# The loads of the scan's B and C rows move from SyncE's queue to ScalarE's

### What does this kernel compute?

```python
xn = _layernorm(x)                                  # x: 4 x 1024 x 512
# Mamba: 512 channels, 16 states
deltaA  = exp(einsum('bld,dn->lbdn', delta, A))
deltaBu = einsum('bld,bln->lbdn', delta * u, Bm)
h = dA * h + dBu                                    # scan over the 1024 tokens of a batch row
y = einsum('bdn,bn->bd', h, c) + u * D
mamba = (y * silu(r)) @ W_out + xs
# experts: 8, top 2, hidden 1792
h = silu(ragged_dot(x_sorted, w1)) * ragged_dot(x_sorted, w3)
moe = combine(ragged_dot(h, w2), topk_w)
return x + mamba + moe
```

### Which lines change?

Both B/C loads of a scan step, and the two at the start of the stage, are issued by ScalarE. The load of `bc0` stands between ScalarE's work on chunk 4 (behind the split of the new chunk, where there is one) and its rounding of the hidden tile; that of `bc1` at the end of the step's body. In each place ScalarE waits for the same count of the scan as SyncE did. SyncE's body has the weights alone, in one call for chunks 0 to 5 instead of three. The two loads at the start come first in ScalarE's work of this stage, where SyncE had them behind the first three chunks.

```diff
 # SyncE
-            def bc_load(m, i):
 ...
             def body(k, scan, final, plain):
                 weights(k, [NF - 1])
-                if scan is None:
-                    weights(k + 1, range(NF - 1))
-                    return
-                row, r, j = scan
-                at = (row * (GROUP - 1) + j) * NS + NS
-                for chunks, i in (((0, 1, 2), 0), ((3, 4), 1), ((5,), None)):
-                    if i is not None:
-                        weights(k + 1, chunks)
-                        eng.wait_ge(scan_step, at + done["q", i, 0])
-                        bc_load(row * NST + j * 2 + 2 + i, i)
-                    else:
-                        weights(k + 1, chunks)
+                weights(k + 1, range(NF - 1))
 ...
                 chunk(e0, 0, f)
-                if f == 2:
-                    for i in range(2):
-                        bc_load(i, i)
             all_steps(eng, body)
-            for i in range(2):
-                eng.wait_ge(bc_in[i], 16 * (ROWS * NST // 2 + 1))
 # ScalarE
+            def bc_load(m, i):
+                eng.dma_start(bc[i][:, :, :].rearrange("p s n -> p (s n)"),
+                              bcast(d["bc"][ds(m, 1), :, :].rearrange("o s n -> o (s n)"), [P, 2 * SEQ])).then_inc(bc_in[i], 16)
+
+            def next_bc(scan, i):
+                row, r, j = scan
+                eng.wait_ge(scan_step, (row * (GROUP - 1) + j) * NS + NS + done["q", i, 0])
+                eng.sem_inc(act_sync, 1)
+                bc_load(row * NST + j * 2 + 2 + i, i)
 ...
                         if scan is not None and f in WHEN:
                             decay(scan, *WHEN[f])
+                        if scan is not None and f == 4:
+                            next_bc(scan, 0)
                         if f < NF:
                             hidden_hi(k, f)
 ...
                 with eng.Else():
                     work(False)
+                if scan is not None:
+                    next_bc(scan, 1)
                 if plain:
                     outputs(k)
 
+            for i in range(2):
+                bc_load(i, i)
             eng.activation(warm[:, :], t.A[:, 0:1], ACT.Exp)
 ...
             all_steps(eng, body, between=lambda: outputs(ROWS * GROUP - 1))
+            for i in range(2):
+                eng.wait_ge(bc_in[i], 16 * (ROWS * NST // 2 + 1))
```

More of the change, by code:

```diff
@@ L830, in weights @@
                         eng.sem_inc(raw_in[f], 48)
-            def bc_load(m, i):
-                eng.dma_start(bc[i][:, :, :].rearrange("p s n -> p (s n)"),
-                              bcast(d["bc"][ds(m, 1), :, :].rearrange("o s n -> o (s n)"), [P, 2 * SEQ])).then_inc(bc_in[i], 16)
             def body(k, scan, final, plain):
                 weights(k, [NF - 1])
-                if scan is None:
-                    weights(k + 1, range(NF - 1))
-                    return
-                row, r, j = scan
-                at = (row * (GROUP - 1) + j) * NS + NS
-                for chunks, i in (((0, 1, 2), 0), ((3, 4), 1), ((5,), None)):
-                    if i is not None:
-                        weights(k + 1, chunks)
-                        eng.wait_ge(scan_step, at + done["q", i, 0])
-                        bc_load(row * NST + j * 2 + 2 + i, i)
-                    else:
-                        weights(k + 1, chunks)
+                weights(k + 1, range(NF - 1))
             e0 = meta(eng, 0, 0, E - 1)
```

### What did one profiled run look like?

How to read it: one execution, slowest core, us unless ns; L and a number is a source line. 1 busy time by engine, 2 the same in 40 slices (tenths; PEclk the granted TensorE clock), 3 DMA queues, 4 the chain that set the end, 5 groups by cost and what they waited for, 6 DMA issues and landing times. The chain is left out here.

```text
span 3503.3 us, 63003 instructions
## 1 busy us (share of the span) xinstructions
PE 3100.9 (89%) x18320; PEld 2593.7 (74%) x18321; DVE 2332.4 (67%) x3017; ACT 1124.5 (32%) x1933; POOL 599.5 (17%) x678
## 2 busy tenths in 40 slices
PE   5698989896699989989979999998999899899469
PEld 3274646564598988889879889897989788798435
DVE  4514141423689688778859887986886888698535
ACT  2203030312334344334334343433343443343200
POOL 0240000000112112211211121121122111122234
PEclk8799999998799999999999999999999999999789
DMA  9212121211668777768677786876777677687789
GB/s 337 106 49 96 51 96 45 91 56 58 203 166 216 201 186 214 190 196 219 166 212 200 180 210 183 224 165 201 181 207 198 180 214 174 202 216 170 196 269 324
DMA packets 298851, 617.36 MB, mean 176 GB/s; under 512 B 25044, under 2 KB 173012, under 8 KB 260088
## 3 DMA queue, kind: packets, MB, share of 16 engines
q0 software_dynamic: 59264, 273.83, 33.1%
q1 hardware_dynamic: 226424, 317.39, 27.7%
q10 hardware_dynamic: 13056, 25.17, 1.9%
HBM read 363.49 MB, written 252.80 MB: 176 GB/s over the span
## 5 line engine op out<-in xcount | busy, mean ns | idle before, releaser
L996 PE MATMUL ph<-x_hi,w_hi 128*128 128x256 f32 x3944 | 1144.4, 290 | 136.9 <-DVE w_lo L1200 58.3
L996 PE MATMUL ph<-x_lo,w_hi 128*128 128x256 f32 x3944 | 1129.3, 286 | 0.0
L996 PE MATMUL ph<-x_hi,w_lo 128*128 128x256 f32 x3944 | 1129.1, 286 | 0.0
L996 PEld LDWEIGHTS ph<-x_hi,w_hi 128*128 128x128 f32 x3944 | 768.4, 195 | 180.2 <-issue 91.3
L996 PEld LDWEIGHTS ph<-x_lo,w_hi 128*128 128x128 f32 x3944 | 769.6, 195 | 12.1
L996 PEld LDWEIGHTS ph<-x_hi,w_lo 128*128 128x128 f32 x3944 | 769.2, 195 | 0.0
L1245 DVE TENSOR_TENSOR_SCAN h_states<-dA,h_states 128x1024 f32<-128x1024 f32 x256 | 585.1, 2286 | 8.4
L1010 PE MATMUL po<-w_hi,h_hi 128*128 128x512 f32 x980 | 390.8, 399 | 24.2 <-DVE h_lo L1226 24.2
L1010 PE MATMUL po<-w_lo,h_hi 128*128 128x512 f32 x980 | 388.1, 396 | 0.0
L1010 PE MATMUL po<-w_hi,h_lo 128*128 128x512 f32 x980 | 383.0, 391 | 0.0
L1082 ACT ACTIVATE h_hi<-hidden 128x256 fp32r<-128x256 f32 x490 | 203.0, 414 | 474.7 <-DVE hidden L1221 471.7
(11 more groups left out here) (182 smaller groups left out, 3703.7 us busy)
## 6 DMA issues: line engine op xcount, KB each, us to landing
bc<-bc_d SPq DMA_DIRECT2D x130, 1024.0 KB, 5.2
ud_d<-h_states POOLq DMA_DIRECT2D x128, 1024.0 KB, 9.5
w_raw<-in_w SPq DMA_DIRECT2D x336, 256.0 KB, 5.3
ys_d<-og POOLq DMA_DIRECT2D x72, 512.0 KB, 6.3
xin<-in_x SPq DMA_DIRECT2D x8, 1024.0 KB, 9.2
xn_d<-xno ACTq DMA_DIRECT2D x8, 1024.0 KB, 10.4
xnT_d<-xnT ACTq DMA_DIRECT2D x8, 1024.0 KB, 8.5
xn_b<-xnT_d SPq DMA_DIRECT2D x4, 2048.0 KB, 9.2
```

Of the source, the lines that this page charges most:

```text
L996: last = eng.matmul(ph[RING4[f]][:, n * SLOTS:(n + 1) * SLOTS], w[f][:, at:at + P], x[:, c, :], start=(n == 0 and c == 0 and p == 0), stop ...
```

### What were the times without the change?

| | us |
|---|---|
| median of 3 runs | 3502.57 |
| the profiled execution, its own time | 3504.76 |
| its span | 3503.3 |
| TensorE busy (PE) | 3100.9 (89%) |
| VectorE busy (DVE) | 2332.4 (67%) |
| ScalarE busy (ACT) | 1124.5 (32%) |
| mean granted TensorE clock | 0.953 of full speed |
| VectorE, one scan of 1024 tokens, L1245 | 2.286 |
| VectorE, one p or q, L1241 and L1248 | 2.289 and 2.286 |
| VectorE, one `w_lo` of a chunk, L1200 | 1.757 |
| VectorE, one small operation on a hidden tile, L1216 | 0.411 |
| ScalarE, one exponential of the scan, L1095 | 1.143 |
| B/C load, 1 MB, x130, from issue to landing, median | 5.2 |
| weight load, 256 KB, x336, from issue to landing, median | 5.3 |

### What was predicted before the run?

TensorE nearly always busy, but VectorE binds steps where new weights come in. 1.5 us plus perhaps 1 us at some 15 changes, 20 to 40 us at most, partly hidden; expected gain about 17 us: 3485 us, range 3455 to 3512.

### What happened to the run time?

The edit saved 1.1% of the run time.

The changed kernel takes 3465.66 us (median of 4 runs, 3462.62 to 3471.20) against 3505.09 us before (4 runs): a ratio of 0.9891, 95% interval 0.9862 to 0.9919, so 39 us or 1.1% less. The forecast was 3485 us, a gain of 17 us: the right direction, inside the range, and less than half of the gain.

The account below looks back on a forecast made before the run.

Parts of the forecast that it names:

- the mechanism: At weight changes, without SyncE's wait for the scan, chunk 5 goes out some 5 us earlier, ahead of the B/C load.
- the size per change: VectorE ahead of chunk 5's split: 1.5 us gained at each of some 15 changes of weights.
- the discount: Expert stage: TensorE's slack hides part of the 20 to 40 us at most, leaving a gain of about 17 us.
- the next chunk: VectorE at the chunk after chunk 5: perhaps 1 us more gained at each of some 15 changes.
- the start: Start of the stage: 2 MB of B/C rows compete with the first weights, 2 to 4 us lost.
- The rival: ScalarE, held by the scan, delays chunks 4 and 6: 2 us at 15 changes, 0.3 us per scan step; 3535 us; slower: 0.15.

### Why the forecast had the direction and less than half of the size

**The cause.** The kernel gained 39 us because chunk 5 of new expert weights no longer waits for the end of the scan step. Before, SyncE waited for it, issued a 1 MB B/C load, and then chunk 5; VectorE stood idle for that chunk at 13 of the 15 changes of weights. VectorE's idle time ahead of all `w_lo` operations (its part of the split of new weights) fell from 144.4 to 105.3 us, 39.1 us; its other waits moved too, but cancelled (11.8 us less ahead of the hidden tiles, 11.6 us more ahead of the scans). That the loads are now issued by ScalarE is not the cause: with the old kernel and only the order of two items changed on SyncE (chunk 5 ahead of the second B/C load) the time was 3466.94 us, and with all B/C loads on ScalarE but SyncE's wait put back ahead of chunk 5 it was 3509.05 us.

**Right: the mechanism.** The forecast named chunk 5, held by the scan's end and behind the 1 MB load, and said that it would go out some 5 us earlier. It does: its last piece is issued 7.8 us instead of 13.0 us into the step (counted from ScalarE's rounding of the next tokens; medians of 15 changes). Of the 5.1 us by which it stood behind its free buffer, the wait was 2.2 us, the load 0.5 us, and SyncE's own reads behind them 2.3 us, which the forecast did not name; no run took these reads away alone. Half of the wording was too narrow: the load need not be ahead in the same queue. With the wait put back and the load on ScalarE's queue, chunk 5 still took 11.4 us to land, against 10.3 us behind it in one queue and 5.1 us in the changed kernel. A late chunk 5 runs into two transfers of 1 MB that the same event releases, the B/C load and an add to memory; with the wait kept and the B/C load left out it landed in 6.6 us, with the wait kept and the add cut to 64 KB in 4.6 us.

**Wrong: the size per change.** The forecast read one change of weights and put VectorE's loss there at 1.5 us, by adding up when VectorE would be ready. The trace has that idle time as a measured number, 2.52 us at that change:

```profile
1090.41 0.42 DVE L1221 SCALAR_TENSOR_TENSOR hidden<-hidden,ph 128x256 f32<-128x256 f32 x1
1093.35 1.76 DVE L1200 TENSOR_TENSOR w_lo<-w_raw,w_hi 128x1536 fp32r<-128x1536 f32 x1 [2.52 <-ACT w_hi L1059]
```

VectorE was ready at 1090.83, not at 1091.8. The forecast took the issue of chunk 6, 1088.27, for the end of chunk 4's `w_lo`, which ended at 1087.64, and added up the following operations without their overlap. That change was also the mildest of the ten usual ones, in which VectorE waited 2.5 to 5.4 us for chunk 5: seven others had 2.6 to 3.6 us, two had 5.0 and 5.4 us. Of the other five, two had no such wait and three had one of about 20 us, told below. Summed over the 15 changes, VectorE's idle time ahead of chunks 5 and 6 was 98.7 us before and 61.7 us after, 37 us less.

**Wrong: the discount.** The forecast took 17 us from 20 to 40, because "TensorE's slack hides a part". Nothing was hidden where it counts: the 31 steps that split new weights took 47.4 us less, for 39.1 us less idle time ahead of `w_lo`; the 39 others took 7.3 us more, which leaves 40.1 us in the stage. In the steps that change weights VectorE has the three operations of the split, scan and experts back to back, and TensorE follows it: at the third change the step went from 38.1 to 34.7 us, 3.4 us, for 3.33 us of idle time. That TensorE is busy 89% of the whole span, and waited for `w_lo` only 58.3 us in its own row, says nothing of these steps.

**Wrong, with a small sum: the next chunk and the start.** The forecast added perhaps 1 us for chunk 6; in the usual changes there was no idle time ahead of its `w_lo` before and up to 1.2 us after, so nothing came. The 2 to 4 us that the first B/C loads were to cost at the start did not show: the first rounding of weights began at 903.25 instead of 900.73 us, but the fourth at 912.78 instead of 915.50 us, and the first step took 41.6 instead of 42.7 us.

**The rival that came in small part.** The way to a slower end was ScalarE, held until the scan step is over, with 2 us lost at each of 15 changes and 0.3 us in each of 64 scan steps (49 us; the 3535 us come out if the gain of 17 us is taken off). It is held: in nearly all the usual changes it starts `w_hi` of chunk 4 at 14.7 instead of 12.4 us into the step, the 2 us that the forecast named. But VectorE takes that chunk at 16.5 us there in both kernels, so the slack swallowed it. The 0.3 us per scan step came in part: VectorE waited 20.0 us ahead of the scans instead of 8.4 us, which is 0.18 us for each of 64 steps, and 16.8 us of it were for ScalarE's exponentials behind the B/C load. With that load back on SyncE it was 9.8 us. The 39 steps that split no new weights have a median of 31.4 us before and after, and means of 31.5 and 31.7 us.

**What did not go.** At three changes of weights VectorE waited about 20 us, and that wait only changed its name: 21.2, 20.4 and 7.7 + 13.7 us ahead of chunks 5 and 6 before, 18.7, 19.2 and 19.1 us ahead of chunk 6 after. They fall on the steps at the end of a row of the scan, where no scan runs and GpSimd also loads four arrays of 1 MB; that those loads are the cause was not tried.

### What carries over to other kernels?

When one queue issues two streams, as SyncE did here, each item inherits the waits of those ahead of it, and so do the issuing engine's own reads for it; put first the item whose buffer is free first, or whose reader is the bound engine, and try the order before moving a stream to another engine. Price an idle time by the bracket in the timeline at every occurrence, not by one of them, and take the discount for slack from the engine that binds in that stretch. After a change, add up idle time by operation, since its releaser can change its name.

### What did the runs show that was not expected?

A load's landing depended more on what was released beside it than on its queue: the same 256 KB piece took 10.3 us from issue to landing behind a 1 MB load in its own queue, 11.4 us beside it from another queue, and 5.1 us when issued some 5 us earlier. This agrees with the Trainium skill ("DMA: Bandwidth & Descriptors", Issuing engines are not separate DMA queues), by which transfers interleave on the same 16 engines whichever engine started them.

The costs did not add up: of a landing of 11.4 us, leaving out the 1 MB load took 4.8 us and shrinking the add of 1 MB to 64 KB took 6.8 us, so that either alone brought the piece back near the 5.1 us of the changed kernel. Why is not shown.
